# Scaled Mamba states summed in PSUM by accumulating transpositions in place of identity products

## The edit

The scaled states `ys` are no longer multiplied by the identity as a row of 512 channels. Each of their four blocks of 128 channels is the stationary operand of a transposition into its part of the same PSUM bank, which accumulates over the 16 states. The sum is thus already turned back (channels on partitions). ScalarE copies it to `yp` in the layout that VectorE reads, TensorE's later transposition of `yp` is gone, and VectorE's `xi * D` addition is cut in two: the first tiles with the turned `yt` from PSUM, the others with `yp` from SBUF. The wait for the copied sums moves from TensorE to VectorE.

```diff
-            yt, yp = sb("yt", [P, 2, 2, DI]), sb("yp", [P, 2, DI])
+            yt, yp = sb("yt", [P, 2, 2, DI]), sb("yp", [P, NE, 2, P])
...
                         if e == 0:
                             pe.wait_ge(dve_done, pr.dve.at(f"{g} y {LAST} {tiles_d(g)[-1]}"))
-                            pe.wait_ge(act_done, pr.act.at(f"{g} sum {len(tiles_p(g)) - 1} out"))
                         for t in tiles_d(g):
                             mm = nc.tensor.transpose(s[:, t * P:(t + 1) * P], yt[:, g % 2, t, e * P:(e + 1) * P], ident)
-                        for k, t in enumerate(tiles_p(g)):
-                            mm = nc.tensor.transpose(s[:, t * P:(t + 1) * P], yp[:, k, e * P:(e + 1) * P], ident)
                         mm.then_inc(pe_done, pr.pe.step(f"{g} yf {e}"))
...
-                        nc.tensor.matmul(bank(SUMS[k]), ident, ys[:, k, :], start=n == 0, stop=n == LAST)\
-                            .then_inc(pe_done, pr.pe.step(f"{g} sum {n} {k}"))
+                        for e in range(NE):
+                            mm = nc.tensor.matmul(bank(SUMS[k])[:, e * P:(e + 1) * P], ys[:, k, e * P:(e + 1) * P], ident,
+                                                  start=(n, e) == (0, 0), stop=n == LAST, is_transpose=True,
+                                                  skip_group_check=True)
+                        mm.then_inc(pe_done, pr.pe.step(f"{g} sum {n} {k}"))
...
                                     if post:
-                                        act.wait_ge(pe_done, pr.pe.at(f"{post - 1} yf {NE - 1}"))
-                                    nc.scalar.activation(yp[:, k, :], bank(SUMS[k]), ACT.Copy)\
+                                        act.wait_ge(dve_done, pr.dve.at(f"{post - 1} yd {NE - 1}"))
+                                    nc.scalar.activation(yp[:, :, k, :], bank(SUMS[k]).rearrange("p (e t) -> p e t", e=NE),
+                                                         ACT.Copy)\
                                         .then_inc(act_done, pr.act.step(f"{post} sum {k} out"))
...
-                                    nc.vector.scalar_tensor_tensor(yg[:, e, 0:w], xi[:, post % 2, e, 0:w],
-                                                                   vec2(post, "D", e), s, ALU.mult, ALU.add)\
+                                    cut = P * len(tiles_d(post))
+                                    nc.vector.scalar_tensor_tensor(yg[:, e, 0:cut], xi[:, post % 2, e, 0:cut],
+                                                                   vec2(post, "D", e), s[:, 0:cut], ALU.mult, ALU.add)\
+                                        .then_inc(dve_done, pr.dve.step())
+                                    if e == 0:
+                                        dve.wait_ge(act_done, pr.act.at(f"{post} sum {len(tiles_p(post)) - 1} out"))
+                                    nc.vector.scalar_tensor_tensor(yg[:, e, cut:w], xi[:, post % 2, e, cut:w],
+                                                                   vec2(post, "D", e),
+                                                                   yp[:, e, 0:len(tiles_p(post)), :].rearrange("p k t -> p (k t)"),
+                                                                   ALU.mult, ALU.add)\
                                         .then_inc(dve_done, pr.dve.step(f"{post} yd {e}"))
```

## The computation

```python
dt = softplus(einsum('bsr,er->bse', dt, dtp_w) + dtp_b)
A = -exp(A_log)
dA = exp(dt[..., None] * A)
dBu = dt[..., None] * Bm[:, :, None, :] * xi[..., None]
def step(h, t):
    da, dbu, c = t
    h = da * h + dbu
    return (h, einsum('bes,bs->be', h, c))      # sum over the 16 states
_, ys = scan(step, h0, (dA, dBu, Cm))
y = ys + xi * D
y = y * silu(z)
return einsum('bse,de->bsd', y, op_w)
```

## The kernel as it stood

| | |
|---|---|
| median of 3 runs | 4353.37 us (4350.71 to 4353.47) |
| profiled execution, its own time | 4339.66 us |
| its span | 4337.9 us |
| granted TensorE clock, mean | 0.957 |
| TensorE busy, whole span | 3670.0 us (85%) |
| VectorE busy, whole span | 3014.9 us (70%) |
| ScalarE busy, whole span | 2371.5 us (55%) |
| GpSimd busy, whole span | 2112.3 us (49%) |
| window 2000 to 2500 us (Mamba): TensorE | 422.54 us |
| the same window: VectorE | 474.78 us |
| the same window: ScalarE | 371.85 us |
| the same window: GpSimd | 401.63 us |

### One profiled run, no edit

How to read it: one execution, slowest core, us unless ns; L and a number is a source line. 1 busy time by engine, 2 the same in 40 slices (tenths; PEclk the granted TensorE clock), 3 DMA queues, 4 the chain that set the end, 5 groups by cost and what they waited for, 6 DMA issues and landing times. The chain is left out here.

```text
span 4337.9 us, 52333 instructions
## 1 busy us (share of the span) xinstructions
PE 3670.0 (85%) x16920; PEld 1925.3 (44%) x16920; DVE 3014.9 (70%) x4072; ACT 2371.5 (55%) x4513; POOL 2112.3 (49%) x2144
## 2 busy tenths in 40 slices
PE   7989999999987688888888878887888768778786
PEld 4435444444443344444444444454444434344443
DVE  4517344373453499998999999999999966464653
ACT  3334233242331577777777677777777736354462
POOL 1104012030120488887888877887788843132231
PEclk9999999999998799999999999999999989898998
DMA  3110000000000533232332233322432110000000
GB/s 150 39 58 1 10 10 1 10 11 10 5 1 10 143 94 89 72 89 83 93 88 74 85 91 88 88 85 72 114 84 82 58 49 1 7 1 7 1 6 5
DMA packets 134302, 224.09 MB, mean 52 GB/s; under 512 B 19152, under 2 KB 118736, under 8 KB 125200
## 3 DMA queue, kind: packets, MB, share of 16 engines
q1 hardware_dynamic: 134032, 220.74, 17.4%
HBM read 190.45 MB, written 30.24 MB: 51 GB/s over the span
## 5 line engine op out<-in xcount | busy, mean ns | idle before, releaser
L2102 POOL TENSOR_TENSOR m_db<-m_u,m_bb 128x512 f32<-128x512 f32 (+1 forms) x1280 | 1464.4, 1163 | 401.4 <-DVE m_hh L2053 398.6
L2053 DVE TENSOR_TENSOR_SCAN m_hh<-psum,m_kept,m_db 128x512 f32<-128x512 f32 (+1 forms) x1024 | 1195.8, 1204 | 22.7 <-ACT psum L1829 21.7
L1829 ACT ACTIVATE psum<-m_dt,m_am 128x512 f32<-128x512 f32 (+1 forms) x1280 | 817.6, 645 | 315.6 <-DVE m_hh L2053 312.4
L1758 PE MATMUL psum<-cst,m_hh 128*128 128x128 f32 x4608 | 652.2, 283 | 316.9 <-DVE m_yt L2068 243.7
L1758 PEld LDWEIGHTS psum<-cst,m_hh 128*128 128x128 f32 x4608 | 523.8, 144 | 725.9 <-DVE m_yt L2068 488.1
L1768 PE MATMUL psum<-m_ys,cst 128*128 128x512 f32 x1024 | 545.8, 616 | 0.0
L2068 DVE SCALAR_TENSOR_TENSOR m_yt<-psum,m_bc,m_yt 128x512 f32<-128x512 f32 x600 | 439.4, 732 | 51.8 <-PE psum L1758 49.4
L833 POOL TENSOR_SCALAR a_pr<-a_pr,a_ri 128x512 f32<-128x512 f32 x256 | 173.8, 692 | 600.6 <-DVE a_ri L647 600.6
L1841 ACT ACTIVATE m_ys<-psum,m_bc 128x512 f32<-128x512 f32 x512 | 345.8, 675 | 32.8 <-PE psum L1758 31.1
L833 POOL TENSOR_SCALAR c_pr<-c_pr,c_ri 128x512 f32<-128x512 f32 x256 | 172.3, 692 | 345.5 <-DVE c_ri L766 345.5
L687 ACT ACTIVATE a_pr<-psum,a_mx 128x512 f32<-128x512 f32 x256 | 173.4, 682 | 265.7 <-DVE a_mx L637 265.7
(11 more groups left out here) (245 smaller groups left out, 5503.1 us busy)
## 6 DMA issues: line engine op xcount, KB each, us to landing
m_bb<-b_rows SPq DMA_DIRECT2D x48, 1024.0 KB, 4.7
m_bb<-b_rows SPq DMA_DIRECT2D x32, 768.0 KB, 4.3
m_xr<-x_line SPq DMA_DIRECT2D x120, 192.0 KB, 4.1
m_xr<-x_line SPq DMA_DIRECT2D x128, 160.0 KB, 3.6
m_xr<-x_line SPq DMA_DIRECT2D x128, 128.0 KB, 3.4
m_xr<-x_line SPq DMA_DIRECT2D x128, 96.0 KB, 3.5
x_line<-m_yg SPq DMA_DIRECT2D x32, 192.0 KB, 3.2
m_wa<-w_in SPq DMA_DIRECT2D x4, 1376.0 KB, 7.4
```

The costliest lines, as they stand in the source:

```text
L1758: mm = nc.tensor.transpose(s[:, e * P:(e + 1) * P], hh[:, (DS * g + n) % HH, e, t * P:(t + 1) * P], ident)
L1829: nc.scalar.activation(bank(DECAY[u % len(DECAY)])[:, 0:w], dt[:, g % 2, e, 0:w], ACT.Exp, scale=am[:, layer_of(g) % 2, e * DS + n:e * DS ...
L2053: nc.vector.tensor_tensor_scan(hh[:, (DS * g + n) % HH, e, 0:w], bank(DECAY[u % len(DECAY)])[:, 0:w], db[:, u % 4, 0:w], kept[:, n, e:e + ...
L2102: nc.gpsimd.tensor_tensor(db[:, u % 4, 0:w], us[:, g % 2, e, 0:w], bb[:, at % 2, n % 4, 0:w], ALU.mult).then_inc(pool_done, pr.pool.step(f ...
```

## Measured

The kernel needs nearly the same time, 0.17% more.

In twelve runs beside each other the changed kernel took 4355.72 us (4347.96 to 4369.13) and the kernel before 4349.37 us (4342.27 to 4355.18): ratio 1.0017, 95% interval [1.0009, 1.0025]. So it is slower, by 6 us between the medians and by 0.17% in the ratio of the runs. The two traces differ by more, 4357.6 against 4337.9 us of span. 7.0 us of that lie ahead of the first Mamba scan, which starts at 1469.59 instead of 1462.60 us, where nothing was changed; runs of one kernel scatter by as much. For the cause I therefore read the stretch from the first to the last scan in each trace, and take ratios from the timed runs.

A forecast was written before the change was run, and what follows sets the result against it. The prediction took VectorE to set the pace in the Mamba layers; 16 us for added instructions less 2 us for the SBUF operand and 2 us for shorter waits gave 12 us more, nearly all on the path: 4364 us, between 4351 and 4375 us.

The forecast's parts named there:

- 16 - 2 - 2 = 12 us: Whole kernel: 16 us for extra VectorE instructions, less 2 us for the SBUF operand, less 2 us for shorter VectorE waits.
- VectorE sets the pace: Stretch of the four Mamba layers: VectorE busy 474.78 of 500 us, TensorE 422.54 us, its costliest groups waiting mostly for VectorE.
- 80 x 205 = 16 us: VectorE's multiply by D: cutting it in two adds eighty instructions, each some 205 ns without its columns, 16 us more.
- The second half reads SBUF, which may give back 2 us: VectorE's second half of the D addition: reading its sum from SBUF instead of PSUM may save 2 us.
- The sums stay level: TensorE's sums: four accumulating transpositions should cost what one product of 512 columns costs, so no change.
- Not on the path, some 2 us: TensorE: turning back finished sums, 26 us busy, falls away off the path; VectorE's 49.4 and 16.4 us waits may shorten 2 us.
- The rival I named: VectorE's wait: slim transpositions pass turned states earlier, half of 49.4 us goes, time 4341 us; no separate chance given.

## Afterwards

### Why the prediction was right in its number and wrong in its steps

The main cause: the change moved one operand of VectorE's addition of `xi * D` from PSUM to SBUF. The new second half reads only SBUF, and it stands still until the GpSimd instruction that it meets is over. With its operand taken from PSUM again (and with it TensorE's 128 transpositions of finished sums, and ScalarE's copy, as they were before), the time was 0.9959 of the kernel before instead of 1.0017, 25 us less. Of that, 21 us are VectorE's shorter busy time in the scan stretch (1952.72 against 1973.89 us). Against this loss stands a gain of 17 us (ratio 0.9960) that the transpositions bring by themselves on TensorE. The net of the two is 8 us, which agrees within the intervals with the measured ratio of 1.0017, 6 us between the medians.

- Predicted 4364 us in a range of 4351 to 4375 us, 11 us more than the 4353.37 us known then. Measured 4355.72 us beside 4349.37 us of the kernel before. Time and direction hold; slower by over 0.2% got the largest chance (0.57), and at 0.17% it came out as the case within 0.2%, which got 0.29. The number was luck: all three terms of the sum 16 - 2 - 2 = 12 us were wrong. The runs gave about 0 for the extra instructions, 25 us more for the operand from SBUF and 17 us less for TensorE, and the errors nearly cancel.
- "VectorE sets the pace" was right, but not the whole of it, as TensorE's gain below shows. In the scan stretch it was busy 1946.48 of 2062.50 us, and what was added to it came through: with the identity products put back and only VectorE's cut kept, the kernel took 1.0069 of the time before, 31 us more.
- "80 x 205 = 16 us" for the extra instructions was right as a sum of lengths and too much as time. With both halves reading PSUM, their lengths add up to 37.8 + 22.8 + 10.9 = 71.5 us where one instruction took 54.8 us, 17 us more. VectorE's busy time rose by only 9.4 us (1952.72 against 1943.36 us with the transpositions alone), for consecutive VectorE instructions overlap in the trace (one of 0.48 us at 3516.45 us, the next at 3516.85 us, 0.08 us before its end). The ratio did not move (0.9959 against 0.9960 with one instruction): VectorE's idle time fell by 8 us (100.5 to 92.2 us), its wait for turned states by 14 us (47.5 to 33.8 us).
- "The second half reads SBUF, which may give back 2 us" was the step that failed on VectorE, in sign as well as in size; it left out the wait for GpSimd. At 256 columns it took 788 ns against 474 ns from PSUM, at 128 columns 550 against 340 ns: 48 x 0.314 + 32 x 0.210 = 22 us. The trace shows the mechanism: 128 columns take 0.34 us with GpSimd idle, 0.91 us under a GpSimd multiplication, ending 0.15 us after it each time. GpSimd is busy 1650 of 2073 us in that stretch, and 75 of the 80 instructions were held up by it. In the kernel before, each of VectorE's frequent Mamba instructions took an operand from PSUM; the names of their operands in the profile show it, and I did not read them for that.
- The Trainium skill has this rule: "SBUF — State Buffer", section "Summary: rules for kernel authors", says that where a VectorE instruction has two SBUF inputs and a GpSimd instruction reads SBUF, the second one to issue is blocked until the first has finished. The trace agrees with it, by the 0.15 us above; three of the 80 instructions let a second GpSimd instruction pass first as well.
- "The sums stay level" on TensorE, four transpositions for the price of one identity product of 512 columns, failed as well. I took two rows of identity products (1.02 us) for two sums; they were the two instructions of one. The counts gave it away before: 1024 instructions for 512 sums. A sum fell from 1.02 to 0.60 us, and the sums from 545.8 to 333.7 us.
- "Not on the path, some 2 us" for a TensorE that is a little emptier followed from that and was too small. With the transpositions alone, everything else as before, the kernel took 4327.06 against 4344.15 us (0.9960). With each transposition issued twice on top of the whole change it took 1.0083 instead of 1.0017. So TensorE's load is on the path, though VectorE is busy 94% of the stretch.
- The rival I named was that slim transpositions let turned states through earlier, so that half of VectorE's 49.4 us wait for them goes and the time is 4341 us. It had the right side of TensorE and, for the gain of the transpositions, the wrong wait. With the transpositions alone that wait stayed (48.0 to 47.5 us). VectorE's idle time fell by 15.5 us there, through the work threaded between the scans: its wait for the output product went from 17.6 to 9.5 us, the scans' wait for ScalarE's decay factors from 31.6 to 23.9 us. With both halves read from PSUM as well, the wait for turned states did fall, to 33.8 us, yet the time was no shorter than with the transpositions alone. Why an emptier TensorE shortens the wait for decay factors is argued and not shown: ScalarE works in order and waits for TensorE's side products before its next decay factor.
- The lower clock was not the cause of the loss. It fell from 0.97 to 0.91 in the scan stretch; with the transpositions alone it fell to 0.93 and the kernel was faster, and with them doubled it rose to 0.95 and the kernel was slower. But beside the lower clock TensorE's other groups grew longer (the transpositions of states from 283 to 297 ns), so that 212 us less for the sums left TensorE's busy time in the scan stretch only 109 us lower (1725.68 to 1616.71 us).

### What to carry to other kernels

Before an operand of VectorE moves from PSUM to SBUF, look whether GpSimd is busy at that time and whether the instruction then reads SBUF alone; in this kernel that cost 0.31 us on an instruction of 0.47 us (256 columns, mean). When an operation on TensorE is replaced, count its instructions per unit of work first: here one fp32 product was two instructions and one fp32 transposition one. An engine at 84% beside one at 94% can still be worth relieving when it feeds the busier one in order: here 141 us less on TensorE (1725.68 to 1584.89 us) gave 17 us.

### What the runs showed of the hardware that was not expected

- VectorE's SBUF-only instruction stood still through a GpSimd instruction and ended 0.15 us after it (128 columns) or 0.28 us after it (256 columns), while GpSimd kept its 0.99 us. One with a PSUM operand ran under GpSimd at full speed (0.34 us).
- Four accumulating transpositions of 128 columns take 0.60 us, one fp32 identity product of 512 columns 1.02 us in two instructions. The accumulating form costs what the plain one does: eight of either take 1.04 us (the accumulating ones in the kernel that issues each twice).
- The granted clock of the scan stretch was 0.97 in the kernel before, 0.91 in the changed one, 0.93 with the transpositions alone and 0.95 with them doubled, and the time did not follow it. In the changed kernel, after TensorE had stood 3.15 us waiting for ScalarE, four product instructions of 512 columns took 3.52 us, where four of the same size took 1.96 us shortly before. The granted clock was 0.53 over the former and 1.00 over the latter: mostly the 1.2 GHz level of its clock instead of 2.4 GHz. The timeline of the changed kernel:

```profile
2511.82 1.96 PE L1644 MATMUL psum<-m_xn,cst 128*128 128x512 f32 x4
...
2520.47 0.76 PE L1755 MATMUL psum<-cst,m_hh 128*128 128x128 f32 x4 [3.15 <-ACT m_yt L1851]
...
2521.02 3.52 PE L1644 MATMUL psum<-m_xn,m_wa 128*128 128x512 f32 x4
```
